# Grouped attention: a unit's result copied ahead of the upper halves, and a scratch of their own for the query squares

### What is the reference?

```python
q = (hidden_states @ Wq).reshape(B, S, N_HEADS, HEAD_DIM)        # 16 heads of 128
k = (encoder_hidden_states @ Wk).reshape(B, S_enc, N_KV_HEADS, HEAD_DIM)   # 4 heads
v = (encoder_hidden_states @ Wv).reshape(B, S_enc, N_KV_HEADS, HEAD_DIM)
q = rms_norm(q, q_norm_w)
k = rms_norm(k, k_norm_w)
k = jnp.repeat(k, groups, axis=2)
v = jnp.repeat(v, groups, axis=2)
scores = jnp.einsum('bqhd,bkhd->bhqk', q, k) * scale
probs = jax.nn.softmax(scores, axis=-1)
out = jnp.einsum('bhqk,bkhd->bqhd', probs, v)
return out.reshape(B, S, N_HEADS * HEAD_DIM) @ Wo
```

### What does the change do?

The squares of a query tile get a tile of their own, `q_squares`. ScalarE's wait before it writes a scratch now counts jobs of the same kind alone. ScalarE copies a unit's result (`take_values`, odd steps) and takes its high half (`split_result`, even steps) ahead of the step's high halves of the probabilities (`probs_high`), no longer behind them. VectorE reduces from the new tile.

```diff
+    of_kind = {kind: [e for e in squared if e[0] == kind] for kind in ("q", "kv")}
+    nth_of_kind = {e: n for some in of_kind.values() for n, e in enumerate(some)}
...
         squares_of = sb("squares_of", [P, 2, 2, DH])
+        q_squares = sb("q_squares", [P, HG * DH])
...
                 if kind in ("q", "kv"):
-                    nth = nth_squared[e]
-                    both = kind == "q" or (nth and squared[nth - 1][0] == "q")
-                    if nth - (not both) > 0:
-
-                        act.wait_ge(squares, nth - (not both))
+                    nth = nth_of_kind[e]
+                    held = nth - (1 if kind == "q" else 2)
+                    if held >= 0:
+
+                        act.wait_ge(squares, nth_squared[of_kind[kind][held]] + 1)
                 act.wait_ge(*filled(e))
                 if kind == "q":
-                    nc.scalar.activation(squares_of[:, :, :, :].rearrange("p a b d -> p (a b d)"), ps_t[:, bank_of(e), :],
-                                         ACT.Square).then_inc(read, 1)
+                    nc.scalar.activation(q_squares[:, :], ps_t[:, bank_of(e), :], ACT.Square).then_inc(read, 1)
...
                 if n < N:
                     exp(n, 0)
                     exp(n, 1)
-                    probs_high(n)
                 if n % 2 and 0 <= (n - 5) // 2 < UNITS:
                     take_values((n - 5) // 2)
                 if n % 2 == 0 and 0 <= n // 2 - 3 < UNITS:
                     split_result(n // 2 - 3)
+                if n < N:
+                    probs_high(n)
...
                     nc.vector.tensor_reduce(q_sq[:, m * HG:(m + 1) * HG],
-                                            squares_of[:, :, :, :].rearrange("p a b d -> p (a b) d"), AX.X, ALU.add
+                                            q_squares[:, :].rearrange("p (h d) -> p h d", d=DH), AX.X, ALU.add
                                             ).then_inc(squares, 1)
...
-                    nc.vector.tensor_reduce(k_sq[0:top, at], squares_of[0:top, nth_squared[e] % 2, 0:at.stop - at.start, :],
+                    nc.vector.tensor_reduce(k_sq[0:top, at], squares_of[0:top, nth_of_kind[e] % 2, 0:at.stop - at.start, :],
```

### Where does the old version spend its time?

The page is one execution under the profiler, slowest core; times in us unless marked ns, Lnnn a source line. Parts: engine busy times, 40 slices in busy tenths (PEclk is TensorE's granted clock), DMA queues, the critical chain, the costliest instruction groups (busy, mean ns, idle before and its releaser), DMA issues. The chain is left out here.

```text
span 1519.9 us, 24089 instructions
## 1 busy us (share of the span) xinstructions
PE 1247.8 (82%) x8420; PEld 1104.7 (73%) x8423; DVE 1193.6 (79%) x2252; ACT 1002.5 (66%) x1834; POOL 534.0 (35%) x419
## 2 busy tenths in 40 slices
PE   5897648888856788989898989998989989988645
PEld 5887637877745677878787878888878888787513
DVE  4676478888857788988878888889888798897377
ACT  4667237787735556777767777677686676776435
POOL 2432243443234442433323334324244143231134
PEclk9999769999978899999999999999999999999878
DMA  6233069899824767778777867687777777768510
GB/s 214 87 129 99 33 225 295 295 294 303 284 69 99 154 138 153 140 142 151 128 134 142 172 135 145 126 152 139 158 147 142 134 131 140 135 122 146 110 56 28
DMA packets 499696, 228.99 MB, mean 151 GB/s; under 512 B 441236, under 2 KB 479256, under 8 KB 499192
## 3 DMA queue, kind: packets, MB, share of 16 engines
q1 hardware_dynamic: 495016, 214.99, 62.5%
q0 software_dynamic: 4560, 12.46, 2.9%
HBM read 106.41 MB, written 11.93 MB: 78 GB/s over the span
## 5 line engine op out<-in xcount | busy, mean ns | idle before, releaser
L2092 DVE SCALAR_TENSOR_TENSOR ga_halves<-ga_probs,ga_inv_sum,ga_halves 128x1024 f16<-128x1024 f32 (+1 forms) x256 | 298.9, 1209 | 0.3 <-issue 0.3
L1924 ACT ACTIVATE ga_probs<-ga_ps_s,ga_neg_max 128x1200 f32<-128x1200 f32 (+1 forms) x256 | 235.5, 928 | 94.6 <-DVE ga_neg_max L2077 90.9
L1932 ACT ACTIVATE ga_halves<-ga_probs,ga_inv_sum 128x1024 f16<-128x1024 f32 (+1 forms) x256 | 233.3, 958 | 93.5 <-DVE ga_inv_sum L2085 63.4
L2117 PE MATMUL ga_ps_m<-ga_pT,ga_v 128*128 128x256 f16 (+1 forms) x1560 | 184.4, 273 | 26.4 <-ACT ga_out_n L1940 26.4
L2072 DVE TENSOR_REDUCE ga_part_max<-ga_ps_s 128x1 f32<-128x1200 f32 x128 | 179.3, 1401 | 26.9 <-PE ga_ps_s L2117 25.5
L2117 PEld LDWEIGHTS ga_ps_m<-ga_pT,ga_v 128*128 128x128 f16 (+1 forms) x1560 | 146.9, 98 | 61.7 <-issue 45.4
L2117 PE MATMUL ga_ps_s<-side_kT,ga_qT 128*128 128x400 f32 (+1 forms) x768 | 159.5, 358 | 19.2 <-ACT ga_probs L1924 15.3
L2117 PE MATMUL ga_ps_t<-side_w_kv,side_encT 128*128 128x256 f32 (+1 forms) x1170 | 157.9, 285 | 18.7 <-DVE ga_v L2044 11.2
L2117 PE MATMUL ga_ps_s<-ga_kT,ga_qT 128*128 128x400 f32 (+1 forms) x768 | 160.2, 359 | 13.0 <-ACT ga_probs L1924 12.0
L2117 PEld LDWEIGHTS ga_ps_t<-side_w_kv,side_encT 128*128 128x128 f32 (+1 forms) x1170 | 145.7, 184 | 25.3 <-DVE ga_v L2044 13.0
L2117 PEld LDWEIGHTS ga_ps_s<-side_kT,ga_qT 128*128 128x128 f32 x768 | 141.2, 195 | 24.8 <-ACT ga_probs L1924 18.3
(11 more groups left out here) (294 smaller groups left out, 2530.8 us busy)
## 6 DMA issues: line engine op xcount, KB each, us to landing
ex_raw<-in_L_ffn_packed SPq DMA_DIRECT2D x63, 704.0 KB
side_w_q_raw<-in_L_xattn_Wq SPq DMA_DIRECT2D x16, 512.0 KB
side_w_q_raw<-in_L_xattn_Wo SPq DMA_DIRECT2D x16, 512.0 KB, 4.7
mix_y_rows<-ex_y SPq DMA_DIRECT2D x63, 128.0 KB
side_enc<-in_ctx_turned SPq DMA_DIRECT2D x12, 512.0 KB, 4.9
ca_keys<-in_ctx_turned SPq DMA_DIRECT2D x12, 464.0 KB, 5.8
ca_cache<-in_ctx SPq DMA_DIRECT2D x4, 1024.0 KB, 7.2
ga_pT<-ga_halves SPq DMA_TRANSPOSE x256, 4.0
```

The costliest lines, as they stand in the source:

```text
L1924: nc.scalar.activation(dst, src, ACT.Exp, bias=neg_max[:, n % 2:n % 2 + 1], accum_out=half_sum[:, n % 4, k:k + 1]).then_inc(exped, 1)
L1932: nc.scalar.activation(halves[n % 2][:, HI, a:z], probs[n % PB][:, a:z], ACT.Copy, scale=inv_sum[:, n % 2:n % 2 + 1]).then_inc(high, 1)
L2092: nc.vector.scalar_tensor_tensor(halves[n % 2][:, LO, a:z], probs[n % PB][:, a:z], inv_sum[:, n % 2:n % 2 + 1], halves[n % 2][:, HI, a:z], ...
L2117: mm = nc.tensor.matmul(out, lhs(a), rhs(c), start=first and n == 0, stop=last and n == 2)
```

### What were the times without the change?

| | |
|---|---|
| device time, median of 3 | 1518.6 us |
| profiled execution: its time / its span | 1521.84 us / 1519.9 us |
| granted TensorE clock, mean | 0.947 |
| busy in the span: PE, PEld, DVE, ACT, POOL | 1247.8, 1104.7, 1193.6, 1002.5, 534.0 us |
| 505 to 1440 us: PE, PEld, DVE, ACT, POOL | 828.28, 739.46, 775.16, 661.40, 318.57 us of 935.00 |
| the same stretch: clock, DMA share | 0.98, 0.74 |
| ACT ga_halves waits for the DMA of ga_pT | 26.6 us, 23 times |
| a group's second `kv` job (912.86 us): ACT idle | 1.50 us |
| DVE idle behind it (913.64 and 915.46 us) | 0.82 and 0.60 us |
| a result's copy, a result's high half (ACT) | 0.45, 0.40 us |
| two high halves of probabilities (ACT) | 1.82 us |

### Did it help?

The kernel now needs 2.5% less time.

The changed kernel took 1481.78 us (median of 4 runs, 1478.14 to 1486.22) against 1519.82 us before (4 runs): a ratio of 0.975, 95% interval 0.9712 to 0.9788, 38.0 us less. The work is the same; the loop around it is shorter.

A forecast was written before the change was run, and what follows sets the result against it. It took the loop crossing VectorE and ScalarE to bound a step, TensorE close behind. Saving 2.0 to 2.5 us a group over 14 groups, taken as 32, 1518.6 - 32 gave about 1487 us, range 1471 to 1502.

The forecast's parts named there:

- the false wait: Grouped attention, ScalarE's first key and value job after a query job: removing its wait gives back 2.9 us a group, at most 40.6.
- TensorE would not follow: Steps with query jobs, TensorE's fullest: it cannot follow all of VectorE's gain, leaving 2.0 to 2.5 us a group, 28 to 35.
- TensorE's 42.5 us of waiting: 54 waits for the result's copy: copying earlier makes about 0.8 us usable in steps with query jobs, little in others.
- the high halves starting 0.45 and 0.40 us later: Odd and even steps: the delay should stay off the path; if on it without the gain, 29 us more, 1547 us.

### Why was the prediction right in its sum and wrong in one of its steps?

The forecast was 1487 us, 1471 to 1502; the kernel took 1481.78. It had the main cause right, but three of its sizes were off: it missed one gain and set two losses too low. That the number came within 6 us is in part luck.

**The main cause is the removal of the false wait.** With the scratch for the query squares alone the kernel took 1476.37 us against 1520.90, 44.5 us less; with the new order alone it took 1528.36, 7.5 us more. Before the change ScalarE's first key job after a query job waited until VectorE had reduced the query squares, which VectorE did only after the next maximum: 28 stalls, 85.2 us. The exponential that stood behind that job started 2.62 us after the start of the negated maximum, and starts 0.19 us after it now. The periods of the two steps behind the query jobs fell from 8.84 and 9.80 to 7.61 and 7.28 us.

**The size of that term was too small.** The forecast let VectorE give back 2.9 us a group, 40.6 us at most, and took off 6 to 13 us because TensorE would not follow, which left 28 to 35. The scratch alone gave 44.5 us. What was missing is a collision on VectorE. Its low halves of the probabilities, right after the second query step, stood in the trace before with 3.66 us where they take 2.02 in other steps: GpSimd's scaling of the queries (2.17 us) had started ahead of the second piece. VectorE had idled 0.60 us for the late exponential, and this had let GpSimd get ahead. With the false wait gone the low halves come first and take 2.02 us; over the kernel their 577-column piece fell from 128.1 to 106.6 us, 21.5 less. TensorE did cap the rest, and by more than forecast: with the scratch alone VectorE waited 43.0 us for scores, 24.4 before, 18.6 more. The sum is 40.6 + 21.5 - 18.6 = 43.5 us, 44.5 measured. In the period after the second query step, in single steps read from the traces, the terms are 1.42 + 1.64 - 0.69 (a wait for scores) = 2.37 us; 2.45 were measured.

**The step that failed is the new order.** The forecast said that copying a unit's result ahead of the high halves makes TensorE's 42.5 us of waiting usable in the full steps, and that the rest of the reordering, the high halves starting 0.45 and 0.40 us later, stays off the path. TensorE's wait did vanish (1.6 us left), and the transposes did stay off the path: ScalarE waits 12.2 us for them, 26.6 before. But the other half of that edit, taking the result's high half early in even steps, costs more than the copy brings, and the forecast had no term for it: with the new order alone step 0 of a group's eight (counted from 0) gained 0.52 us, steps 4 and 6 lost 0.55 and 0.49, and the kernel lost 7.5 us. It releases GpSimd's subtraction for the low half of the result, 0.75 us, into the first piece of VectorE's low halves, which then takes 1.85 us, 1.28 alone. Over the kernel that piece grew from 181.3 to 206.6 us, and steps 4 and 6 from 6.50 and 6.48 to 7.05 and 6.97. There VectorE's low halves lie in the loop that sets the step. In step 0 the piece is stretched too, at no cost, since VectorE waits for scores there: 7.57 us with the stretch, 7.52 without. With the high half put back behind, and all else as changed, the kernel took 1469.15 us; with ScalarE's order as changed and GpSimd held until the high halves of the probabilities were written, 1463.09. In both the piece is at 181.4 us again. That is 12.6 and 18.7 us less than the whole change, with the kernel before at 1519.34 and 1519.82 us in the two sessions; as ratios, 0.9649 (0.9604 to 0.9695) and 0.9636 (0.9593 to 0.9679) against 0.975 (0.9712 to 0.9788). It shows the collision, not ScalarE's order, as the cost.

**What the copy ahead is worth stays small.** With the scratch in place and the high half behind, the copy ahead in all odd steps took the group from 57.30 to 56.61 us in single profiled executions, mostly in step 0 (8.01 to 7.52), and VectorE's wait for scores from 43.0 to 35.4 us. The times, 0.9715 and 0.9649 of the kernel before, have intervals that overlap (0.9682 to 0.9747, 0.9604 to 0.9695), so its size is not settled. The forecast had placed its value in the steps that hold TensorE's query jobs, and step 0 is one of them. That step's gain comes from the copy in the steps late in the group: with the copy ahead in steps 1 and 3 only, step 0 stayed at 8.01 us.

### What carries over to other kernels?

A buffer shared by two kinds of jobs makes an engine wait for the consumer of the other kind; price it by what stands behind the stalled job in the same engine, here the exponential. When an instruction moves earlier, follow whom it releases: a GpSimd operation of 0.75 us that is off every path made two of a group's eight steps 0.49 and 0.55 us longer. A mean over mixed forms hides such a stretch; look at each form alone, before and after, even if its work is untouched. And look for the same stretch where it was always there: step 5 of a group has one in the kernel before and after, where the 1024-column piece takes 2.26 us instead of 1.28 (the lines stand in the next section). No run here removes it, so what it is worth is open.

### What did the runs show of the hardware?

VectorE's subtraction with two SBUF inputs and GpSimd's wide elementwise operations did not run side by side in these traces. The 1024-column piece took 1.28 us undisturbed and 1.85 beside a GpSimd span of 0.75 us; the pair of pieces took 2.02 us undisturbed and 3.66 when GpSimd's 2.17 us had started ahead of the second piece. A third place is step 5, in each of groups 1 to 14 of every kernel here (2.06 to 2.30 us); the lines are of the kernel after:

```profile
858.82 1.26 POOL L1812 TENSOR_TENSOR side_kn<-side_kn,side_k_scale 128x640 f32<-128x640 f32 x1
858.90 2.26 DVE L2095 SCALAR_TENSOR_TENSOR ga_halves<-ga_probs,ga_inv_sum,ga_halves 128x1024 f16<-128x1024 f32 x1
```

In all three places VectorE's piece grows by about the time that GpSimd still runs behind the piece's start, less 0.2 us: 0.57 for 0.77, 1.64 for 1.84 (this piece starts at 916.99), 0.98 for 1.18. The profile counts the stretch as busy time, not as a wait.

With GpSimd's scaling of 2.20 us starting at 894.36, after both pieces had begun (892.78, 2.02 us), VectorE was not stretched. GpSimd can be the one that is held: in the kernel before, its subtraction that started at 918.79, during VectorE's stretched pair (915.79, 3.66 us), took 1.26 us, where it takes 0.73 to 0.75 in the other lines shown. GpSimd's 128x8 power, 1.64 us, ran beside both pieces (892.63 against 892.78) and left them at 2.02 us.

The Trainium skill, "SBUF — State Buffer", "Who interferes with whom", says that the order of issue decides which side blocks; the two cases around the scaling of the queries agree. The starts in the profile do not show it for the subtraction: GpSimd's stands 0.02 us behind VectorE's (881.52 and 881.50), and yet VectorE was held.
